# Attention products copied out of PSUM by ScalarE and added to node sums by GpSimd

### What is the reference?

```python
proj = (x @ gat_w.T).reshape(n, NH, FOUT)                    # NH = 4, FOUT = 64
e = leaky_relu(s_src[src] + s_tgt[tgt], 0.2)
exp_e = exp(e - max(e))
denom = segment_sum(exp_e, tgt, num_segments=n)
attn = exp_e / (denom[tgt] + 1e-16)
agg = segment_sum(proj[src] * attn[:, :, None], tgt, num_segments=n)
...
def step(h, t):                                              # the Mamba scan, 16 states a channel
    dA_t, dBx_t, C_t = t
    h = dA_t * h + dBx_t
    return (h, h @ C_t)
_, y = lax.scan(step, zeros, (dA, dBx, Cm))
```

### What was edited?

ScalarE copies each product from PSUM to a new SBUF buffer `out` of eight blocks (`move`), behind the weighing in its program. GpSimd adds the blocks to the node sums: its gathers come in pairs, and behind each pair stand the two additions of the beat two steps earlier. What was one fused multiply and add for the first block of a beat is two operations there. TensorE's products now wait for the copy out of their PSUM buffer, not for the addition. VectorE's calls of `add` go away, throughout the phase.

```diff
+    def move(self, a, d, h, which=range(STEP)):
+        s = 2 * d + h
+        for j in which:
+            a.wait_ge(self.summed, s * STEP + j + 1 + 2 * STEP)
+            a.wait_ge(self.added, s * STEP + j + self.ADDED - STEP + 1)
+            a.copy(self.out[:, j, :], self.pa[:, j % 2, 0:ROW]).then_inc(self.moved, 1)
+
+    def add(self, g, d, h, tiles, which):
+        s = 2 * d + h
+        for j in which:
+            g.wait_ge(self.moved, s * STEP + j + 3)
+            g.sem_inc(self.gone, 1)
+            g.wait_ge(self.added, s * STEP + j + self.ADDED)
+            g.sem_inc(self.gone, 1)
+            sums, product = self.ag[:, ds(tiles[j], 1), :].rearrange("p a c -> p (a c)"), self.out[:, j, :]
             if j == 0:
-                v.wait_ge(self.fallen, s + 1)
-                v.scalar_tensor_tensor(sums, sums, self.fall[:, h:h + 1], product, ALU.mult, ALU.add).then_inc(self.added, 1)
-            else:
-                v.tensor_tensor(sums, sums, product, ALU.add).then_inc(self.added, 1)
+                g.wait_ge(self.fallen, s + 1)
+                g.sem_inc(self.gone, 1)
+                g.tensor_tensor(sums, sums, self.fall[:, h:h + 1].broadcast_to([P, ROW]), ALU.mult).then_inc(self.shrunk, 1)
+                g.wait_ge(self.shrunk, s + 1)
+                g.sem_inc(self.gone, 1)
+            g.tensor_tensor(sums, sums, product, ALU.add).then_inc(self.added, 1)
...
+    def fetch(self, g, d, h, older):
+        s = 2 * d + h
+        g.wait_ge(self.picked, s + 1)
+        g.sem_inc(self.passed, 1)
+        if older:
+            tiles = load_tiles(g, self.registers, self.own, (s - 2) * STEP)
+        for j in range(0, STEP, 2):
+            g.wait_ge(self.summed, s * STEP + j + 2)
+            g.sem_inc(self.passed, 1)
+            for q in (j, j + 1):
+                g.indirect_dma_start(self.rows[:, h * STEP + q, :], None, self.table,
+                                     bass.IndirectOffsetOnAxis(ap=self.ix[:, h, q:q + 1], axis=0)).then_inc(self.landed[h].sem, 16)
+            if older:
+                self.add(g, d - 1, h, tiles, (j, j + 1))
...
     # products, on TensorE
-            pe.wait_ge(self.added, s * STEP + j + self.ADDED - 1)
+            pe.wait_ge(self.moved, s * STEP + j + 1)
...
     # the scan, on ScalarE
+                            before = preceding(d + N0, p)
                             grow(pair, c, n * 4 + p * 2, 0)
-                            ga.weigh(a, *preceding(d + N0, p), FIRST)
+                            ga.weigh(a, *before, FIRST)
+                            ga.move(a, *before, FIRST[:2])
                             grow(pair, c, n * 4 + p * 2 + 1, 1)
+                            ga.move(a, *before, FIRST[2:])
                             keep(pair, n * 4 + p * 2, 0)
-                            ga.weigh(a, *preceding(d + N0, p), REST)
+                            ga.weigh(a, *before, REST)
+                            ga.move(a, *before, REST[:2])
                             keep(pair, n * 4 + p * 2 + 1, 1)
+                            ga.move(a, *before, REST[2:])
                             ga.powers(a, d + N0, p)
...
     # the scan, on VectorE
                             outputs(pair, 0)
-                            tiles = ga.tiles(v, *before)
-                            ga.add(v, *before, tiles, FIRST)
                             multiply(pair, t, 1)
                             scan(pair, n * 4 + p * 2 + 1, 1)
-                            ga.add(v, *before, tiles, REST)
                             ga.scores(v, d + N0, p)
```

More of the change, by code:

```diff
@@ L2078, in __init__ @@
         self.picked, self.hot, self.turned_hot, self.looked, self.joined, self.topped = (ph.sem("at_" + n) for n in ("picked", "hot", "turned_hot", "looked", "joined", "topped"))
+        self.moved, self.gone, self.shrunk = ph.sem("at_moved"), ph.sem("at_gone"), ph.sem("at_shrunk")
+        self.out = ph.sb("at_out", [P, STEP, ROW])
         self.turned, self.risen, self.told, self.held, self.powered, self.fallen = (ph.sem("at_" + n) for n in ("turned", "risen", "told", "held", "powered", "fallen"))
@@ L2106, in prepare @@
             v.tensor_copy(self.ix[:, h, :], self.gi[:, h * STEP:(h + 1) * STEP]).then_inc(self.picked, 1)
-        self.registers = [v.alloc_register(f"ga_tile{j}") for j in range(STEP)]
     def clear(self, v, stored):
@@ L2147, in rise @@
         v.tensor_tensor(self.run[:, :], self.run[:, :], self.peak[:, :], ALU.max).then_inc(self.risen, 1)
-    def tiles(self, v, d, h):
-        return load_tiles(v, self.registers, self.own, (2 * d + h) * STEP)
-    def add(self, v, d, h, tiles, which=range(STEP)):
+    def move(self, a, d, h, which=range(STEP)):
         s = 2 * d + h
         for j in which:
-            v.wait_ge(self.summed, s * STEP + j + 1 + 2 * STEP)
-            v.wait_ge(self.added, s * STEP + j + self.ADDED)
-            sums, product = self.ag[:, ds(tiles[j], 1), :].rearrange("p a c -> p (a c)"), self.pa[:, j % 2, 0:ROW]
-            if j == 0:
-                v.wait_ge(self.fallen, s + 1)
-                v.scalar_tensor_tensor(sums, sums, self.fall[:, h:h + 1], product, ALU.mult, ALU.add).then_inc(self.added, 1)
-            else:
-                v.tensor_tensor(sums, sums, product, ALU.add).then_inc(self.added, 1)
+            a.wait_ge(self.summed, s * STEP + j + 1 + 2 * STEP)
+            a.wait_ge(self.added, s * STEP + j + self.ADDED - STEP + 1)
+            a.copy(self.out[:, j, :], self.pa[:, j % 2, 0:ROW]).then_inc(self.moved, 1)
@@ L2166, in pick @@
     def pick(self, v, d, h):
         v.tensor_copy(self.ix[:, h, :], self.gi[:, ds((2 * d + h + 2) * STEP, STEP)]).then_inc(self.picked, 1)
-    def gather(self, g):
[L2172 to L2181, removed]
+    def fetch(self, g, d, h, older):
[12 more added lines that the diff above has]
+                self.add(g, d - 1, h, tiles, (j, j + 1))
@@ L2183, in keys @@
+    def gather(self, g):
+        self.registers = [g.alloc_register(f"ga_tile{j}") for j in range(STEP)]
+        self.fetch(g, 0, 0, False)
+        self.fetch(g, 0, 1, False)
+        with g.Fori(0, STEPS // 2 - 1) as i:
+            self.fetch(g, i + 1, 0, True)
+            self.fetch(g, i + 1, 1, True)
+        for h in range(2):
+            d = STEPS // 2 - 1
+            self.add(g, d, h, load_tiles(g, self.registers, self.own, (2 * d + h) * STEP), range(STEP))
     def keys(self, sp, d, h):
@@ L2555, in _ @@
                 a.sem_inc(zput, 2)
+                a.sem_inc(ga.moved, 2)
                 with a.Fori(0, NG) as i:
@@ L2562, in beat @@
                     ga.weigh(a, *preceding(d, h))
+                    ga.move(a, *preceding(d, h))
                     ga.powers(a, d, h)
@@ L2576, in _ @@
                         ga.weigh(a, *preceding(i + C0, q // 2), REST if q % 2 else FIRST)
+                        ga.move(a, *preceding(i + C0, q // 2), REST if q % 2 else FIRST)
                         if q % 2:
@@ L2607, in _ @@
                 ga.weigh(a, C0 + 1, 1)
+                ga.move(a, C0 + 1, 1)
                 bend(0)
@@ L2612, in _ @@
                 ga.weigh(a, C0 + 2, 0)
+                ga.move(a, C0 + 2, 0)
                 bend(1)
@@ L2616, in _ @@
                 ga.weigh(a, C0 + 2, 1, FIRST)
+                ga.move(a, C0 + 2, 1, FIRST)
                 take_rows(2)
                 ga.weigh(a, C0 + 2, 1, REST)
+                ga.move(a, C0 + 2, 1, REST)
                 take_rows(3)
@@ L2624, in _ @@
                 ga.weigh(a, S0, 0, FIRST)
+                ga.move(a, S0, 0, FIRST)
                 take_rows(5)
@@ L2629, in _ @@
                 ga.weigh(a, S0, 0, REST)
+                ga.move(a, S0, 0, REST)
                 take_rows(6)
@@ L2636, in _ @@
                 ga.weigh(a, S0, 1)
+                ga.move(a, S0, 1)
                 log_of(1, 0)
@@ L2659, in _ @@
                             pair = (c * (STATES // 4) + n) * 2 + p
+                            before = preceding(d + N0, p)
                             grow(pair, c, n * 4 + p * 2, 0)
-                            ga.weigh(a, *preceding(d + N0, p), FIRST)
+                            ga.weigh(a, *before, FIRST)
+                            ga.move(a, *before, FIRST[:2])
                             grow(pair, c, n * 4 + p * 2 + 1, 1)
+                            ga.move(a, *before, FIRST[2:])
                             keep(pair, n * 4 + p * 2, 0)
-                            ga.weigh(a, *preceding(d + N0, p), REST)
+                            ga.weigh(a, *before, REST)
+                            ga.move(a, *before, REST[:2])
                             keep(pair, n * 4 + p * 2 + 1, 1)
+                            ga.move(a, *before, REST[2:])
                             ga.powers(a, d + N0, p)
                 ga.weigh(a, STEPS // 2 - 1, 1)
+                ga.move(a, STEPS // 2 - 1, 1)
             @b.vector
@@ L2681, in beat @@
                     ga.one_hots(v, d, h)
-                    if not first:
```

(15 more changed lines are left out.)

### What did one profiled run look like?

How to read it: one execution, slowest core, us unless ns; L and a number is a source line. 1 busy time by engine, 2 the same in 40 slices (tenths; PEclk the granted TensorE clock), 3 DMA queues, 4 the chain that set the end, 5 groups by cost and what they waited for, 6 DMA issues and landing times. The chain is left out here.

```text
span 7287.8 us, 96903 instructions
## 1 busy us (share of the span) xinstructions
PE 5415.7 (74%) x21749; PEld 4051.9 (56%) x21750; DVE 3687.7 (51%) x9817; ACT 1726.5 (24%) x4788; POOL 3388.6 (46%) x3362
## 2 busy tenths in 40 slices
PE   4885887968878888878999588665656666518686
PEld 2443666856666666666788466454424444304366
DVE  8885555544545544544000555523368888673311
ACT  2980000210000000002223000122355555512233
POOL 5887773247757757760111677224334444210012
PEclk8996565975565565568999556687767777759788
DMA  1002333633333333330355333245424444410045
GB/s 27 2 2 65 105 105 70 205 116 105 105 94 105 104 93 105 104 92 31 111 193 180 111 105 104 51 130 173 136 61 120 124 125 127 116 50 10 24 133 162
DMA packets 408590, 725.21 MB, mean 100 GB/s; under 512 B 93858, under 2 KB 268460, under 8 KB 407852
## 3 DMA queue, kind: packets, MB, share of 16 engines
q0 software_dynamic: 157408, 404.80, 20.9%
q1 hardware_dynamic: 250940, 317.67, 13.9%
q10 hardware_dynamic: 144, 1.64, 0.1%
HBM read 644.32 MB, written 79.13 MB: 99 GB/s over the span
## 5 line engine op out<-in xcount | busy, mean ns | idle before, releaser
L685 PE MATMUL a_pa<-a_oh,a_rows 128*128 128x128 f32 x8320 | 2249.6, 425 | 486.3 <-DMA a_rows<-table,a_ix 174.8
L639 POOL DMA_INDIRECT a_rows<-table,a_ix x2080 | 1975.6, 950 | 789.3 <-issue 572.0
L685 PEld LDWEIGHTS a_pa<-a_oh,a_rows 128*128 128x128 f32 x8320 | 1773.5, 299 | 962.4 <-issue 678.5
L672 DVE TENSOR_TENSOR t_sb<-t_sb,a_pa 128x256 f32 x2080 | 873.7, 420 | 1096.7 <-PE a_pa L685 999.7
L1315 POOL DMA_INDIRECT e_xb<-table,source x188 | 181.0, 963 | 1544.3 <-POOLq L85 766.9
L2180 POOL DMA_INDIRECT mx_at_rows<-heads,mx_at_ix x416 | 499.3, 1200 | 662.7 <-PE mx_at_pa L2226 556.6
L1293 DVE TENSOR_TENSOR e_ys<-e_py,e_bl 128x256 f32<-128x256 f32 x188 | 79.8, 425 | 964.0 <-PE e_py L1240 964.0
L1228 PE MATMUL e_phid<-e_xt,e_w 128*128 128x256 f32 (+1 forms) x2800 | 525.0, 345 | 4.6 <-DMA e_b<-in_L_ffn_b 2.4
L255 POOL DMA_INDIRECT rec<-es_recs,es_tgt x350 | 450.4, 1287 | 161.2 <-issue 161.2
L1240 PE MATMUL e_py<-e_wl,e_h 128*128 128x256 f32 x2288 | 512.4, 380 | 0.0
L1272 ACT ACTIVATE e_h<-e_phid,e_b 128x256 f32<-128x256 f32 (+1 forms) x760 | 332.5, 438 | 690.7 <-PE e_phid L1228 673.2
(11 more groups left out here) (574 smaller groups left out, 6233.7 us busy)
## 6 DMA issues: line engine op xcount, KB each, us to landing
mx_work<-bc SPq DMA_DIRECT2D x160, 320.0 KB, 3.5
e_w<-in_L_ffn_W SPq DMA_DIRECT2D x33, 1024.0 KB, 5.0
a_rows<-table,a_ix POOLq DMA_INDIRECT x2080, 2.8
e_wl<-in_L_ffn_W SPq DMA_DIRECT2D x32, 1024.0 KB, 8.0
e_wl<-in_L_ffn_Wd SPq DMA_DIRECT2D x32, 1024.0 KB, 5.5
ybuf<-e_ys POOLq DMA_DIRECT2D x78, 256.0 KB, 5.8
e_w<-in_L_ffn_w SPq DMA_DIRECT2D x16, 1024.0 KB
e_wl<-in_L_ffn_w SPq DMA_DIRECT2D x16, 1024.0 KB, 8.0
```

The source lines that it names most:

```text
L639: g.indirect_dma_start(rows[:, j, :], None, table, bass.IndirectOffsetOnAxis(ap=ix[:, j:j + 1], axis=0)).then_inc(landed[j].sem, 16)
L672: v.tensor_tensor(acc[:, :, ts(tile, P)], acc[:, :, ts(tile, P)], pa[:, j % NB, 0:D].rearrange("p (k n) -> p k n", k=KD), ALU.add).then_in ...
L685: mm = pe.matmul(pa[:, j % NB, q * P:(q + 1) * P], rows[:, j, q * P:(q + 1) * P], oh[:, j, :], start=True, stop=True)
```

### What were the times without the change?

| what | before |
|---|---|
| time, median of 3 runs | 7291.14 us (7287.93 to 7298.53) |
| the profiled execution: time / span | 7289.58 us / 7287.8 us |
| busy, of the whole span | PE 5415.7, DVE 3687.7, ACT 1726.5, POOL 3388.6 us |
| the phase with attention and scan | about 5140 to 6323 us of the span |
| its last part, with the scan | about 5480 to 6320 us, 40 beats |

### What happened to the run time?

The kernel now needs 1.4% more time.

The changed kernel takes 7389.73 us (7385.73 to 7396.69, 6 runs) against 7288.95 us before (7283.5 to 7298.53, 6 runs): 1.0138 times as long, 95% interval 1.0125 to 1.0151. The profiled execution took 7393.34 us, its span is 7391.5 us.

What follows compares the result with a forecast made beforehand. VectorE bounded the old scan at 21.0 us a beat; GpSimd would become the narrow place at 22.9. Over 40 beats that adds 76 us, plus 10 for hindrance, giving 7375 us against 7288.95 before, range 7240 to 7490.

Steps and rivals of the forecast that it cites:

- VectorE's relief: Scan stage: additions leaving VectorE save some 4.6 us a beat, alone giving 16.5 to 17 us, some 160 us less.
- The sum for GpSimd: Scan beat: gathers 9.9 us, issue gaps 1.9, nine operations with gaps 11.1; together 22.9 us, 1.9 over the old beat.
- Mutual hindrance: Scan: GpSimd's additions suffer from and hinder VectorE's work beside them, as gathers do; 10 us added.
- The prediction's sum: Whole forecast: 76 us over 40 scan beats plus 10 us for hindrance, expecting 7375 us.
- harmless to the scan: ScalarE in the scan: eight copies a beat, each under 817 ns, raise 11.9 us to at most 18.4, below the old beat.
- strongest other way: Scan: gathers 950 ns, additions 0.72 us without gaps, GpSimd about 16 us, beat near 18, about 7170 us; no separate chance.

### Why the kernel became slower, and why the prediction held

**The main cause.** GpSimd's own serial work sets the beat of the scan (a beat handles eight tiles of edges, and the scan has 40 of them). In the 918 us of the scan it is busy 745.5 us with gathers (369.9), additions (342.3) and scalings (33.5), and its idle time is nearly all its own: 103.0 us of issuing and 55.7 us of waiting for its own additions, against 3 us for TensorE and ScalarE together. That is 22.9 us a beat where the kernel before had 21.2. Without the additions and scalings on GpSimd, all else kept, the beat fell to 16.5 us and the kernel from 7389.73 to 7117.77 us. With twice the blocks in the buffer between ScalarE and GpSimd it stayed at 7385.58, so the coupling through that buffer is not the cause.

**What VectorE's relief is worth.** The prediction took VectorE for the bound of the old scan, and put its relief from the additions, taken alone, at a beat of 16.5 to 17 us, some 160 us less over the scan. The kernel without any additions showed 16.5 us, and a scan 186 us shorter than before. So the claim that VectorE's program bounded the old scan held; the gain was there, and GpSimd took it.

**The sum for GpSimd.** It was forecast as 22.9 us a beat from gathers 9.9, gather gaps 1.9, nine operations at 0.9 us and nine gaps at 0.33 us. The total met the measured 22.9, but every term was mis-sized, in both directions. The additions took 1.05 us on average and the scaling 0.84, not 0.9. The gaps before them came to 1.4 us a beat (54 us in the scan), not 3.0. The gathers took 9.2 us a beat and their gaps 3.0. The prediction is right in the sum more than in its parts, and that the parts cancelled is luck.

**Mutual hindrance.** The prediction expected the additions to suffer and to hinder beside VectorE's work, and gave 10 us for it. The mechanism is shown and the price was too low. An addition takes 0.73 us while VectorE stands still and 1.05 us on average in the scan. With VectorE's two multiplications turned into one-input passes, the additions fell to 0.89 us and the scan by 49 us, to 867.8 us; so at least 1.2 us of every beat was this collision, as the scans still collided, and it is most of the 71 us by which the scan grew. The single instructions of the traces say the same. In the changed kernel's scan, the 238 additions that overlap a VectorE instruction of over 0.4 us with two SBUF inputs take 1166 ns on average, and the other 88 take 729 to 749. With the one-input passes, none of the 223 additions without such an overlap, the ones beside a pass included, took more than 768 ns. VectorE paid too: its multiplications grew from 819 and 813 to 1052 and 1050 ns and its scans from 1536 to 1671, some 100 us in all. Its additions had cost 137 us, so its busy time hardly fell (711.91 to 704.98 us, in windows of 840 and 918 us). That cost is hidden only because VectorE now waits 171.8 us for gathered rows.

The Trainium skill ("SBUF — State Buffer", "Who interferes with whom") says that a VectorE instruction with two SBUF inputs and a GpSimd instruction that reads SBUF exclude each other, and that a VectorE instruction with at most one, outside its two-port modes, does not. The runs agree in direction: beside the same additions, the two-input multiplications took 1052 ns and the one-input passes 804.

**Outside the scan.** The prediction's sum held nothing but the scan: 76 us for the beat and 10 for hindrance. This step missed. The scan grew by 71 us, 18 us came ahead of it and 13 us behind it; that the time of 7389.73 us lies so near the forecast of 7375 is in part luck. Behind the scan, GpSimd ends with additions of 0.73 us where VectorE had ended with 0.42 us, and 7.7 us pass from its last addition to the next phase's first transfer, against 1.1 us before: 6.6 of the 13 us. Without the additions the stretch behind the scan was still 19.9 us against 8.4 before, so most of the 13 us is not the additions' own length. Ahead of it, leaving out the additions brought the 18 us down to 10. With the additions back on VectorE and the copies kept it was 40 us, and VectorE waited 112 us for copies, where its additions had waited 83 us for products before. How the 18 us divide between late copies and slow additions was not isolated.

**ScalarE.** The prediction took its copies to be harmless to the scan, at most 0.82 us each. They took 0.37 us, and with the copies kept and the additions back on VectorE the scan was 25 us shorter than before. Over the whole kernel that variant was 0.2% slower than the kernel before (7300.9 against 7285.99 us), because of the part ahead of the scan.

**The other side.** The prediction's strongest other way, a beat near 18 us, needed gathers of 950 ns and additions of 0.72 us without gaps. The gathers took 1167 ns and the additions 1050.

An estimate, not tried: at 0.73 us for an addition and 0.62 us for a scaling, their lengths beside an idle VectorE at the phase's end, GpSimd would have 111 us less to do in the scan (320 additions and 40 scalings), and the scan would be about 806 us, shorter than before. How to arrange the work so was not tried.

### What carries over to other kernels?

Before moving work to an engine that looks half idle, add up its whole serial program for one round, with issue gaps, and compare that with the round of the present bound: here 18.6 us of work and 4.3 us of gaps made 22.9 against 21.2. Price the moved instruction as it runs beside the work that stays, not alone; 0.73 us became 1.05 beside two-input VectorE work. A run in which the moved work is left out shows at once whether the relief was real (here 16.5 us a beat) and who took it.

### What was unexpected of the hardware?

- GpSimd's additions lengthen VectorE's multiplications by 28% on average (819 to 1052 ns) and its scans by 9% (1536 to 1671). Single multiplications pay much or nothing: in the changed kernel's scan the 149 that overlap an addition or scaling take 1.32 us on average, and the other 171 take 793 to 879 ns. A one-input pass beside them took 804 ns. But the bfloat16 comparison of 1024 columns with a per-partition number, which also has one large input, went from a median of 480 ns to 840.
- A gather of this phase takes 0.94 to 0.99 us where VectorE is idle or reads PSUM, and more beside the scan: on average 1237 ns before, 1167 in the changed kernel, 1119 with the one-input passes, 1138 with the additions back on VectorE, and 1438 when the beat was shortest, without additions. The long ones go with VectorE's two-input work as the additions do: in the kernel before, the 235 gathers that overlap such an instruction of over 0.4 us take 1332 ns on average, the other 77 take 942 to 949. VectorE's instructions did not suffer by it (at most 822 ns for a multiplication before). No run tested this for gathers alone.
- Where GpSimd's additions end the phase, 7.7 us pass from the last of them to the next phase's first transfer; where VectorE's ended it, it was 1.1 us. What fills the 7.7 us was not isolated.
